# Moving all element-wise work of GpSimd to VectorE in a two-layer recurrent kernel

### Which function is being tuned?

```python
f = sigmoid(x @ W_f.T + b_f); i = sigmoid(x @ W_i.T + b_i)
s = f + i + EPS
log_ret = log(f / s + EPS); C = cumsum(log_ret, axis=1)
scaling = exp(C[:, -1:] - concat(0, C)[:, :-1])          # product of the later f/s
hidden = cumsum(scaling * (i / s) * (x @ W_h.T + b_h), axis=1) + exp(C) * cond[:, None]
x1 = x + hidden                                            # layer 0
xp = x1 @ Wx + b
h_t = tanh(xp_t + h_{t-1} @ Wh), h_{-1} = cond             # 64 steps, one after the other
out = x1 + h                                               # layer 1
```

### Which lines change?

POOL keeps only the two instructions that make the identity matrix. Its element-wise instructions are written as DVE instructions in a new order. The decay chain adds EPS in the same instruction (`scalar_tensor_tensor`), so the separate passes that add EPS, on POOL and ACT, go. Prefix steps take both halves in one 128x128 instruction and alternate with decay steps. Logarithms and exponentials are taken for chunks n = 0 and n = 1 alone, then for (2,3), (4,5), (6,7). Four candidates instead of three are multiplied in early (m = 0 to 3), two instead of three are moved by ACT, and candidates that share the bank pair CAND wait for `w_ready` of the one before. The 44 unread products of PE become 20.

The core of the diff (the new order of DVE is shown as far as the chain of waits goes):

```diff
-        CAND_ORDER = [7, 6, 5, 0, 4, 3, 1, 2]
-        CAND_BANK = [CAND, CAND, CAND, XT, 0, 2, CAND, 0]
-        EARLY_AFTER = {2: 0, 4: 1, 6: 2}
+        CAND_ORDER = [7, 6, 5, 4, 0, 3, 1, 2]
+        CAND_BANK = [CAND, CAND, CAND, CAND, XT, CAND, 0, 2]
+        EARLY_AFTER = {1: 0, 3: 1, 5: 2, 6: 3}
         EARLY = len(EARLY_AFTER)
+        INVERTED = [(0,), (1,), (2, 3), (4, 5), (6, 7)]
...
-            for n in range(0, NCH, 2):
-                sigmoids(n)
-                if n + 2 < NCH:
-                    split_x(n + 2)
-                sigmoids(n + 1)
-                inverses(n)
+            for group in INVERTED:
+                for n in group:
+                    sigmoids(n)
+                    if n + 2 < NCH:
+                        split_x(n + 2)
+                inverses(group)
...
+            def i_by_den(n):
+                dve.wait_ge(inv_ready, n + 1)
+                nc.vector.tensor_tensor(q_s[:, chunk_of(n)], q_s[:, chunk_of(n)], den[:, n % RING], ALU.mult)\
+                    .then_inc(i_inv_ready, 1)
...
             def prefix(c, t):
+
                 if c == 0 and t == 0:
                     return
...
+                before = q_s[:, c, :, cols(t - 1)] if t else q_s[:, c - 1, :, cols(T - 1)]
+                now = q_s[:, c, :, cols(t)]
+                nc.vector.tensor_tensor(now, now, before, ALU.add).then_inc(s_steps, 1)
+
+            def decay(c, t):
+
+                if c or t:
+                    dve.wait_ge(d_steps, T * c + t)
+                before = r_d[:, c + 1, :, cols(t - 1)] if t else r_d[:, c, :, cols(T - 1)]
+                now = r_d[:, c + 1, :, cols(t)]
+                nc.vector.scalar_tensor_tensor(now, now, EPS, before, ALU.add, ALU.mult).then_inc(d_steps, 1)
...
+            denominator(5)
+            chunk_split(7)
+            suffixes(3)
+            by_suffix(2)
+            by_suffix(3)
+            product(2)
+            ratio(4)
+            i_by_den(4)
+            suffixes(4)
+            denominator(6)
+            ratio(5)
+            i_by_den(5)
+            denominator(7)
+            suffixes(5)
+            by_suffix(4)
+            product(3)
+            x_sum(0)
+            ratio(6)
+            suffixes(6)
+            ratio(7)
+            suffixes(7)
+            i_by_den(6)
+            i_by_den(7)
...
-            moved_product(3)
-            q_last(2)
+            product(CAND_ORDER.index(3))
             moved_product(2)
+            dve.wait_ge(w_moved_ready, 2)
+            dve.wait_ge(w_ready, 2 * (EARLY + 1))
...
                 if c + 2 < NCH:
+                    x_sum(c + 2)
                     for t in range(T):
+                        decay(c + 2, t)
                         prefix(c + 2, t)
-                    for th in range(2):
-                        first_layer(c + 2, th)
+                    plus_decay(c + 2, None)
+                    first_layer(c + 2, None)
...
-                        if CAND_ORDER[before] in MOVED:
-                            pe.wait_ge(cand_moved, 2 * MOVED_ORDER.index(CAND_ORDER[before]) + a + 1)
-                        else:
-                            pe.wait_ge(w_ready[a], before + 1)
+                        pe.wait_ge(w_ready, 2 * before + a + 1)
...
-                        pe.wait_ge(w_second_ready, 2)
+                        pe.wait_ge(w_ready, 2 * (EARLY + 1))
...
-                keep_warm(2, 2, COLS)
...
+            for done, count in [(suf_steps, HALVES * T * (NCH - 1) + k) for k in range(2, HALVES * T + 1, 2)]:
                 pe.wait_ge(done, count)
-                keep_warm(2, 2, COLS)
+                keep_warm(0, 1, COLS)
```

More of the change, by code:

```diff
@@ L534, in prefix @@
                     return
[L535 to L546 removed]
+                if c or t > 1:
+                    dve.wait_ge(s_steps, T * c + t - 1)
@@ L571, in _ @@
             nc.vector.memset(first[:, :], 0.0).then_inc(ones_ready, 1)
-            nc.vector.memset(eps_col[:, :], EPS).then_inc(ones_ready, 1)
             nc.vector.memset(ones[:, :], 1.0).then_inc(ones_ready, 1)
@@ L578, in _ @@
             weight_split(2)
-            dve.wait_ge(ones_ready, 4)
-            def product(m):
-                for a in range(HALVES):
-                    weighted(m, a)
+            dve.wait_ge(ones_ready, 3)
+            multiplied, scaled = [], []
             def suffixes(n):
@@ L613, in _ @@
             nc.vector.tensor_copy(bx_part[:, :], bx_3[:, :]).then_inc(bx_ready, 1)
-            for n in range(0, NCH, 2):
-                if n:
-                    ratio(n - 2)
-                denominator(n)
-                if n + 2 < NCH:
-                    chunk_split(n + 2)
-                if n:
-                    suffixes(n - 2)
-                if n >= 4:
-                    product(n // 2 - 1)
-                denominator(n + 1)
-                if n + 3 < NCH:
-                    chunk_split(n + 3)
-                if n == 2:
-                    product(0)
-                if n:
-                    ratio(n - 1)
-                    suffixes(n - 1)
-            ratio(NCH - 2)
-            suffixes(NCH - 2)
-            dve.wait_ge(u_first_ready, 1)
-            suffixes(NCH - 1)
+            denominator(0)
+            chunk_split(2)
+            ratio(0)
+            i_by_den(0)
+            denominator(1)
+            suffixes(0)
+            chunk_split(3)
+            by_suffix(0)
+            ratio(1)
+            i_by_den(1)
+            denominator(2)
+            chunk_split(4)
+            suffixes(1)
+            product(0)
+            denominator(3)
+            chunk_split(5)
+            by_suffix(1)
+            ratio(2)
+            i_by_den(2)
+            suffixes(2)
+            denominator(4)
+            chunk_split(6)
+            ratio(3)
+            i_by_den(3)
+            product(1)
+            denominator(5)
[21 more added lines that the diff above has]
+            i_by_den(7)
             for th in range(2):
-                q_last(0, th)
-                weighted_first(th)
+                by_suffix_first(th)
+                product_first(th)
                 for t in range(th * T // 2, (th + 1) * T // 2):
@@ L643, in _ @@
                         dve.wait_ge(w_first_ready, 2 * th + 2)
+                    decay(0, t)
                     prefix(0, t)
+                plus_decay(0, th)
                 first_layer(0, th)
                 if th == 1:
-                    i_by_den_second()
+                    by_suffix(6)
                 x1_rest(0, th)
-            q_last(1)
-            product(CAND_ORDER.index(1))
-            dve.wait_ge(w_second_ready, 2)
+            moved_product(1)
+            x_sum(1)
+            dve.wait_ge(w_moved_ready, 1)
             for t in range(T):
+                decay(1, t)
                 prefix(1, t)
             for th in range(2):
+                plus_decay(1, th)
+            for th in range(2):
                 first_layer(1, th)
+            by_suffix(5)
             for th in range(2):
                 x1_rest(1, th)
-            moved_product(3)
-            q_last(2)
+            product(CAND_ORDER.index(3))
             moved_product(2)
+            dve.wait_ge(w_moved_ready, 2)
+            dve.wait_ge(w_ready, 2 * (EARLY + 1))
             for c in range(NCH):
```

228 lines of the change are left out of this document (78 added, 150 removed).

### Where does the old version spend its time?

How to read it: one execution, slowest core, us unless ns; L and a number is a source line. 1 busy time by engine, 2 the same in 40 slices (tenths; PEclk the granted TensorE clock), 3 DMA queues, 4 the chain that set the end, 5 groups by cost and what they waited for, 6 DMA issues and landing times.

```text
span 243.5 us, 3486 instructions
## 1 busy us (share of the span) xinstructions
PE 212.2 (87%) x1280; PEld 181.8 (75%) x1280; DVE 184.2 (76%) x369; ACT 109.9 (45%) x240; POOL 122.6 (50%) x112
## 2 busy tenths in 40 slices
PE   6799999996969974379997973989999999999992
PEld 6688888885848853258876873878898898899991
DVE  1376439699999999998789999999999996221121
ACT  2365896977194383131033121333426252624341
POOL 1000082848749699958195198969486870000000
PEclk9999999997998999659999995899999999999999
DMA  6963303300000000000000000203003012030306
GB/s 131 277 164 89 86 3 84 90 0 0 0 0 3 0 0 0 0 1 0 4 0 0 3 0 0 68 20 89 0 0 89 0 46 44 9 79 0 86 10 165
DMA packets 4999, 9.99 MB, mean 41 GB/s; under 512 B 1460, under 2 KB 2935, under 8 KB 4983
## 3 DMA queue, kind: packets, MB, share of 16 engines
q1 hardware_dynamic: 4160, 9.77, 15.7%
q10 hardware_dynamic: 822, 0.01, 0.2%
HBM read 5.58 MB, written 4.19 MB: 40 GB/s over the span
## 4 chain that ended last, share of the span: by engine, by line
PE 44%; DVE 40%; ACT 5%; issue 4%; DMA 3%; SPq 1%; DVEq 0%
PE ps L812 16%; DVE suf L481 11%; PE ps L713 10%; DVE q_s L540 9%; PE ps L786 7%; PE ps L830 5%; DVE r_d L468 3%; DVE x_lo L550 3%; DVE den L462 3%; DMA h_t<-in_L_cond_W_h 3%; DVE den L545 2%; DVE suf L562 2%; PE ps L821 2%; PE ps L778 2%; DVE q_s L493 2%
## 5 line engine op out<-in xcount | busy, mean ns | idle before, releaser
L812 PE MATMUL ps<-h_t,wh_f 128*128 128x128 f32 x504 | 78.3, 286 | 1.6 <-ACT h_t L384 1.6
L812 PEld LDWEIGHTS ps<-h_t,wh_f 128*128 128x128 f32 x504 | 65.9, 194 | 4.5 <-ACT h_t L384 1.8
L384 ACT ACTIVATE h_t<-ps 128x64 f32<-128x64 f32 x128 | 28.1, 225 | 77.2 <-PE ps L812 77.2
L713 PE MATMUL ps<-x_hi,wt_lo 128*128 128x512 f32 x96 | 39.4, 411 | 3.8 <-ACT r_d L343 2.1
L540 DVE TENSOR_TENSOR q_s<-q_s 128x64 f32<-128x64 f32 x126 | 42.5, 411 | 0.1
L481 DVE SCALAR_TENSOR_TENSOR suf<-r_d,suf 128x64 f32<-128x64 f32 x128 | 38.9, 379 | 0.1
L713 PE MATMUL ps<-x_lo,wt_hi 128*128 128x512 f32 x96 | 38.5, 401 | 0.0
L713 PE MATMUL ps<-x_hi,wt_hi 128*128 128x512 f32 x96 | 38.2, 398 | 0.0
L244 POOL TENSOR_TENSOR q_s<-q_s,den 128x1024 f32<-128x1024 f32 x7 | 17.7, 2533 | 31.7 <-ACT den L356 31.5
L280 POOL TENSOR_TENSOR r_d<-r_d 128x128 f32<-128x128 f32 x55 | 30.1, 547 | 3.3
L271 POOL TENSOR_TENSOR den<-x_hi,x_lo 128x1024 f32<-128x1024 f32 x8 | 21.0, 2625 | 20.9 <-DVE suf L562 7.7
(11 more groups left out here) (80 smaller groups left out, 317.4 us busy)
## 6 DMA issues: line engine op xcount, KB each, us to landing
x_rows<-in_x SPq DMA_DIRECT2D x16, 256.0 KB, 4.1
out_x<-x_rows SPq DMA_DIRECT2D x14, 256.0 KB, 3.1
out_x<-x_rows SPq DMA_DIRECT2D x2, 192.0 KB, 2.7
h_t<-in_L_cond_W_f SPq DMA_DIRECT2D x1, 256.0 KB, 5.0
h_t<-in_L_cond_W_i SPq DMA_DIRECT2D x1, 256.0 KB, 5.5
h_t<-in_L_cond_W_h SPq DMA_DIRECT2D x1, 256.0 KB, 6.9
wx_f<-in_L_cond_Wx SPq DMA_DIRECT2D x1, 256.0 KB, 6.7
wh_f<-in_L_cond_Wh SPq DMA_DIRECT2D x1, 256.0 KB, 7.3
```

The source lines that it names most:

```text
L384: nc.scalar.activation(h_t[:, c % 2, a, cols(t)], ps[:, 4 * (c % 2) + 2 * a + t % 2, cols(t // 2)], ACT.Tanh)\
L713: last = nc.tensor.matmul(to, w[:, dk, rows], at(v[:, c, dk]), start=start and n == 0, stop=stop and n == 2, skip_group_check=True)
L812: return nc.tensor.matmul(bank[:, :, cols(t // 2)], wh_f[:, dk, a * P:(a + 1) * P], twice, start=False, stop=dk == 1, skip_group_check=True)
```

### How long did it take before?

| what | value |
|---|---|
| median of 3 runs | 246.24 us (245.03 to 246.72) |
| the profiled execution | 245.26 us, its span 243.5 us |
| busy PE / DVE / ACT / POOL | 212.2 / 184.2 / 109.9 / 122.6 us |
| first tanh of chunk 0 starts at | 119.86 us in the span |
| first tanh of chunk 3, of chunk 7 | 175.59 us, 228.50 us |

### What was predicted before the run?

DVE was taken to bound the gate stage and the recurrence's first half, PE the rest. Chunk 1's start at 129.7 + 15.3 + 13.7 + 52.5 + 15.0 = 226.2 span, 228.0 execution; forecast 227.5, range 221 to 235.

### Faster or slower?

New time over old: 0.931, so faster.

The changed kernel takes 228.53 us (median of 4 executions, 228.11 to 230.91) where the kernel before took 245.68 beside it: ratio 0.931, 95% interval 0.926 to 0.935. The forecast was 227.5, in a range of 221 to 235. The profiled execution took 228.52, its span 226.7, at a mean granted clock of 0.972. Some executions on this chip show a lower clock and are some per cent longer (none to three of a run's two to six); the times and ratios here are those of the others, and where the profiled execution alone is left, no ratio is given.

The account below looks back on a forecast made before the run.

Parts of the forecast that it names:

- Prices: Costs of DVE instructions with POOL silent: 1.14 us per 128x1024, 0.14 per 128x64 step, 0.21 per 128x128 step.
- Slower: Rival: long DVE times come from PE's and ACT's traffic, not POOL, and stay; 268 us, chance 0.04.
- The gate stage: First denominator to forward stage: DVE work 64.2, waits 12.8, handovers 0.7; forward stage at 97.6, 11.9 us earlier.
- The clock: Gaps on PE before the recurrence can drop its clock to half for about 3 us, losing 1.5 of work.
- +1.4: Allowance for PE's clock falling behind the gap ahead of candidate 3 in the gate stage; at least 0, at most 4.
- Chunk 0: Recurrence's first chunk, ended by DVE's work for chunk 1 and chunk 3's product; 29.2 us from the forward stage's start.
- +1.5: Allowance for PE's clock behind the gap of some 2.4 us ahead of chunk 3's product, at chunk 0's end.
- Chunks 1 to 7: Rest of the recurrence, no longer held by DVE: 15.3, 13.7, four at 13.12, then 15.0 us to the end.
- The logarithms: Gate stage on ACT: groups of one mean eleven table loads for nine; possible drain of up to 2.8 us left out.

Follow-up runs that it names:

- the runs with additions: Changed kernel plus 40 GpSimd additions of 128x512 beside the gate stage, reading SBUF, result unread: 262.85 us in the profiled execution.
- the run with the memsets: Changed kernel plus 110 GpSimd memsets of 128x512 beside the gate stage, writing an unread tile and reading nothing: 228.49 us, ratio 0.933.
- the filled gap: Changed kernel plus eight unread 128x512 products in PE's gap of 2.33 us that ends chunk 0: 227.16 us, ratio 0.925.

### Why was the prediction right, point by point?

- **Prices.** 128x1024 at 1.14, suffix steps at 0.14 and product pairs at 1.33 were read from the earlier trace rows; after shows 1.13 to 1.14, 0.14 and 1.32. The estimate of 0.21 for a 128x128 step, by a line between two sizes, measured 0.20. Two of the rows read for this carry the wrong heading: in the earlier trace rows POOL starts at 41.49, 0.15 behind the denominator's start, and it is POOL's instruction that is long there (3.35, the shortest of its kind 2.39); in the earlier trace rows the ratio at 66.97 falls into a pause of POOL from 66.83 to 68.05. The prices do not hang on them. Slower, whose condition was that the long durations are not POOL's doing, is refuted by the runs with additions and with memsets.
- **The gate stage.** From the first denominator to the forward stage I had 97.6 - 19.9 = 77.7; it took 100.03 - 21.16 = 78.9. The waits add up to 14.2 where I walked through to 12.8, the two largest at 3.30 and 2.73 where I had 2.9 each. The other 1.3 of the late start lie ahead of the change: the first denominator came at 21.16, not 19.86, and with it the forward stage and the first tanh (109.23) stand just behind the 97 to 100 and 106 to 109 that I had named. The timeline of PE before, then in the changed kernel, and the changed kernel's window behind it:

```profile
11.26 0.66 PE L694 MATMUL ps<-ident,h_t 128*128 128x128 f32 x4 [0.66 <-DMA h_t<-in_L_cond_W_h]
```

```profile
11.36 0.66 PE L664 MATMUL ps<-ident,h_t 128*128 128x128 f32 x4 [2.47 <-DMA h_t<-in_L_cond_W_h]
```

```profile
13.00:16.00 3.00, 3.00 (x11) 2.53 (x10) 1.16 (x2) 1.43 (x2) 0.00 (x0) 0.52 0.52 117
```

The transfer of W_h lets PE go on at nearly the same time in both. What differs is the clock behind it: 0.52 here, 1.00 in the same window before, so that the first gates come late. I had called that start unchanged. Over the fourteen profiles the first denominator starts at 19.50 to 20.08 in the six whose matmuls run at full clock there, and at 20.75 to 22.18 in the other eight (in seven of them the granted clock falls to 0.50 there, in one only the length of the first gates' matmuls shows it, 0.63 where others take 0.40). So this 1.3 us is not the edit's.
- **The clock: the step that failed.** I put +1.4 at the gap ahead of candidate 3 and let the one ahead of chunk 3's candidate go as harmless. Those two gaps measured 2.01 and 3.29, and the clock held behind both; it fell behind 2.07 ahead of the gates at 56.26, a place that I had not named. And there it cost next to nothing. In the run with the memsets the clock holds behind the same gap (2.08, ahead of 56.57), as its window shows:

```profile
57.00:60.00 3.00, 3.00 (x15) 2.47 (x14) 2.84 (x10) 3.00 (x6) 2.71 (x6) 1.00 0.00 0
```

Its gate stage takes 78.6 for 78.9, and its waits add up to 14.1 for 14.2: with PE faster there, the next candidate stands 1.27 us for a bank instead. So a term of 1.4 measured at most 0.3, and the sum of the gate stage came right because the waits, clock or no clock, were 1.4 longer than I had walked through to. That is luck. Taking the pair of gaps in the earlier trace rows as a border between falling and holding was the error. Behind the gap of 2.07 to 2.09 at this place the clock fell in five profiles of the changed kernel and its variants and held in eight; behind the gap of 3.28 or 3.29 after the last gates it held in four and fell in eight. In three of these eight the first matmul is still at its full pace and the fall comes about 1 us later, as in the run with the memsets:

```profile
89.39 0.50 PE L691 MATMUL ps<-x_hi,wt_lo 128*128 128x512 f32 x1 [3.28 <-DVE q_s L417]
```

```profile
91.00:93.00 2.00, 2.00 (x7) 1.54 (x6) 1.97 (x8) 0.00 (x0) 0.00 (x0) 0.50 0.00 0
```

- **Chunk 0.** Forecast 29.2 + 1.5 = 30.7 from the forward stage to chunk 1, the +1.4 lying ahead of it; measured 130.18 - 100.03 = 30.15, and the +1.5 is in it, as the filled gap shows. The terms that I listed for DVE add up to 23.8, not to the 24.5 that I wrote; the trace has 24.4 (123.01 + 1.40 - 100.03), with a wait of 0.70 for ACT's first split that is not in my list. That chunk 3's product ends the chunk was right: moving it cut the chunk by 3.9, the clock's 1.5 included.
- **Chunks 1 to 7.** 15.3, 13.7, 13.1 and 15.0 for the end were forecast; 15.08, 13.72, 13.1 (chunk 3 13.49) and 14.9 measured.
- **The logarithms.** I costed the order as a whole and never the single logarithms by themselves, and I called eleven loads for nine two table pairs more; it is one pair. Put back to pairs they cost 235.28 - 228.53 = 6.8 us; eight multiplications put back on POOL cost 234.37 - 228.52 = 5.9. Each was measured alone against the kernel as changed, and they are not parts that must add up.
